# Adding the maxima's row inside the score matmuls of the first self pair, in place of a transfer into their stack

## The chip, the cores and the metric

The kernel runs on one core of a Trainium2 chip. The metric is device time in microseconds (us) of one execution; lower is better. Times inside an execution come from one profiled execution and count from the start of its span.

## The reference

A decoder layer on x of 8 batches x 128 tokens x 256 channels: windowed self-attention, cross-attention and a mixture of experts, each behind a layer norm and with a residual. The part that matters is the first one:

```python
def _forward(x, w_qkv, w_out, w_c1, w_c2):
    ...
    q = q * cos + _rotate_half(q) * sin
    k = k * cos + _rotate_half(k) * sin
    scores = jnp.einsum('bhqd,bhkd->bhqk', q, k) * scale
    ...
    keep = (rel >= 0) & (rel < window)
    scores = jnp.where(keep[None, None], scores, -jnp.inf)
    attn = jax.nn.softmax(scores, axis=-1)
    out = jnp.einsum('bhqk,bhkd->bhqd', attn, v)
    out = out.transpose(0, 2, 1, 3).reshape(B, S, EMB)
    return out @ w_out.T
...
x = x + _L0_attn_ref(_layernorm(x, axis=-1), ...)
x = x + _L0_xattn_ref(_layernorm(x, axis=-1), ctx_2048, ...)
x = x + _L0_ffn_ref(_layernorm(x, axis=-1), ...)
```

There are 16 heads of 16 channels.

## The kernel before

The eight batches are taken in four pairs (j = 0 to 3). Each pair passes three stages: self-attention, cross-attention, experts. In the steady state three pairs are in work at once, one in each stage, and the instructions of each engine are written out by hand in one order; engines meet only through semaphores. The first pair has nothing to be mixed with, so its self-attention runs nearly alone, from 8 to 60 us.

Self-attention of a pair needs the scores twice. fp32 products are made from bf16 parts: queries and keys are split into three bf16 parts, and transfers put the parts one under another into two stacks, `stack1[j][0]` (queries) and `stack1[j][1]` (keys), of 96 rows (`A_ROWS`), each head a slice of its own. First `self_max_scores` computes scores with queries on the partitions, in eight groups of four heads (two batches, four groups each), and VectorE takes the row maxima (`self_max`, L1725). `self_max_parts` negates the maxima and splits them into three bf16 parts, `self_turn_max` transposes them on TensorE (L675) into a PSUM bank, and ScalarE copies them to `mT1` (L1251): 48 rows (3 parts x 16 heads) x 256 queries. Then a transfer, issued on ScalarE's queue in `self_max_row` (L1247), puts `mT1` under the queries' stack as rows 96 to 98. The keys' stack has ones there, so the second computation of scores, transposed, with keys on the partitions (`self_exp_scores`, L690 and L694, 99 rows, `B_ROWS`), yields score minus maximum, and ScalarE's exponential (L1256) follows. L690 is a 512-column matmul that brings the mask. For pairs 2 and 3 the same transfer is issued by the sync queue.

The second computation goes in eight steps (c = 0 to 7): scores of four heads into one of two banks (bank 6, `MISC`, and bank 0), then the values product of the step before (`self_values`, L707, fp32), which waits for its exponential. Values of four steps gather in bank 7 (`DOWN`); ScalarE copies them to `o1` (L1262) after the fourth and the eighth, and the fifth values product waits for the first copy. `self_place` (L724) puts each head's output to its channels, VectorE divides (L1740, L1742), and the projection of the output (L735) follows. In the same stretch ScalarE and GpSimd split the keys of the first cross pair. After the first pair's second placing, TensorE goes to the maxima scores of pair 1 (L662, L666).

Between the turn of the maxima and the exponential scores stand eight matmuls whose result nobody reads (`keep_busy`, L640): 512 columns each, into bank 7, issued while TensorE waits for the transfer. There are other such groups later, which the change leaves alone.

Of the kernel before, what the change touches and what calls it, by code (L numbers as in the profile page):

```python
# [32 lines left out]
BF16 = mybir.dt.bfloat16  # L33
ALU = mybir.AluOpType
ACT = mybir.ActivationFunctionType
AX = mybir.AxisListType

P = 128
B, D = 8, 256
PAIRS = B // 2  # L40
H = 16
# [14 lines left out]
A_ROWS, B_ROWS = MAX_ROW, MAX_ROW + 3  # L56
# [7 lines left out]
UP0, UP1, MISC, DOWN = 4, 5, 6, 7  # L64
# [54 lines left out]
def wait(engine, sem, count):  # L119

    if count > 0:
        engine.wait_ge(sem, count)
# [46 lines left out]
def decoder(nc, x, ctx_in, mask, wqkv, wout, wq, wk, wv, bq, bk, bv, ebias, gate, w13, w2,  # L169
            cos, sin, keep_qk, keep_kq, ident, lower, out):  # L170
    with ExitStack() as stack:
        def sb(name, shape, dt=F32):
            return stack.enter_context(nc.sbuf_tensor(name, shape, dt))

        def sem(name):
            return stack.enter_context(nc.semaphore(name))
# [16 lines left out]
        id_f = sb("id_f", [P, P])  # L193
        id_b = sb("id_b", [P, P], BF16)
        lower_sb = sb("lower_sb", [P, E, E])


        x_in = sb("x_in", [P, 2, 2, D])
# [22 lines left out]
        mT1 = sb("mT1", [3 * H, D], BF16)  # L221
# [13 lines left out]
        stack1 = (stack1_own, stack1_second, stack1_own, stack1_own)  # L235
# [62 lines left out]
        consts = sem("consts")  # L298
# [30 lines left out]
        mrow1_ld = sem("mrow1_ld")  # L329
        scores_b1 = sem("scores_b1")  # L330
# [266 lines left out]
        def _(pe):  # L597
# [10 lines left out]
            def self_project(j, n):  # L608
                pe.wait_ge(xT1_sb, j + 1)
                if j == 0:  # L610
                    pe.wait_ge(ld_qkv[n], 16)
                elif j == 1:
                    pe.wait_ge(rope_read, 1 + n)
                elif n == 1:
                    pe.wait_ge(v1_ready, j + 1)
                elif j == 2:
                    pe.wait_ge(attn_ready, 1)
                else:
                    pe.wait_ge(x2_chain, x2_read(2 * (j - 3) + 1))
                for t in range(2):  # L620
                    for k in range(KT):
                        mm = pe.matmul(ps[:, (UP1, UP0)[n], D * t:D * (t + 1)],  # L622
                                       wqkv_sb[:, k, D * n + P * t:D * n + P * (t + 1)], xn1T[:, k, :],
                                       start=(k == 0), stop=(k == KT - 1))
                mm.then_inc(proj1, 1)
# [11 lines left out]
            def keep_busy(times, bank):  # L637

                for _ in range(times):
                    pe.matmul(ps[:, bank, :], id_b[:], keep_sb[:, 0].rearrange("p g s -> p (g s)"), start=True, stop=True)  # L640
# [30 lines left out]
            def self_turn_max(j):  # L671
                pe.wait_ge(mparts1_ready, j + 1)
                mT = ps[:, MISC, :].bitcast(BF16)
                for a in range(2):
                    mm = pe.transpose(mT[:, P * a:P * (a + 1)], mparts1[:, a], id_b[:])  # L675
                mm.then_inc(mT1_ps, 1)

            def self_exp_scores(j, c, banks):
                a, h0 = c // 4, 4 * (c % 4)
                if c == 0:  # L680
                    pe.wait_ge(mrow1_ld, 16 * (j + 1))
                    pe.wait_ge(mT1_sb, j + 1)
                    if j < 2:
                        pe.wait_ge(fill_ones[j], 1)
                elif c == 1 and j == 0:
                    pe.wait_ge(v1_ready, 1)
                elif c >= len(banks):
                    pe.wait_ge(exp1, 8 * j + c - len(banks) + 1)
                bank = ps[:, banks[c % len(banks)], :]
                pe.matmul(bank, id_b[:], keep_sb[:, 1].rearrange("p g s -> p (g s)"), start=True, stop=False,  # L690
                          skip_group_check=True)
                for n in range(4):
                    cols = slice(P * a, P * (a + 1))
                    mm = pe.matmul(bank[:, P * n:P * (n + 1)], stack1[j][1][0:B_ROWS, h0 + n, cols],  # L694
                                   stack1[j][0][0:B_ROWS, h0 + n, cols], start=False, stop=(n == 3),
                                   skip_group_check=True)
                mm.then_inc(scores_b1, 1)

# [305 lines left out]
            def body(i, has_experts, has_self, has_next):  # L1004
                j, s, f = i + 1, i + 2, i - 1
                for step in range(9):
                    if step == 0:
                        for u in LEAD[0]:
                            cross_max_scores(i, 0, u, u % 2)
                    if has_self and step < 8:  # L1010
                        self_exp_scores(j, step, (MISC,))
                    if has_next and step == 0:
                        self_turn(s)
                    if has_experts and step == 0:
                        cross_place(f, 1)
                    if has_self and step > 0:
                        self_values(j, step - 1)
                    if step > 0:
                        for u in LEAD[step]:
                            cross_max_scores(i, 0, u, u % 2)  # L1020
                    if has_next and step == 1:
                        self_project_v(s)
                    if has_next and step == 2:
                        self_project(s, 0)
                    if has_next and step == 4:
                        self_project(s, 1)
                    if has_self and step == 6:
                        self_place(j, 0)
                    if has_experts and step == 7:
                        experts_turn(f)  # L1030
                    if has_experts and step == 8:
                        experts_score(f)
# [46 lines left out]
            self_project_v(1)  # L1079
            for n in range(2):  # L1080
                self_project(1, n)
            pe.wait_ge(consts, 2)
            for c in range(8):
                self_max_scores(0, c)
            cross_project_keys(0)
            cross_project_values(0)
            self_turn_max(0)
            keep_busy(8, DOWN)
            for step in range(9):
                if step < 8:  # L1090
                    self_exp_scores(0, step, (MISC, 0))
                if step > 0:
                    self_values(0, step - 1)
                if step == 6:
                    self_place(0, 0)
# [14 lines left out]
            for step in range(9):  # L1110
                if step < 8:
                    self_exp_scores(1, step, (MISC,))
                if step > 0:
                    self_values(1, step - 1)
                for u in FIRST_STEPS[step]:
                    cross_max_scores(0, 0, u, u % 2)
                if step == 1:
                    self_project_v(2)
                if step == 2:
                    self_project(2, 0)  # L1120
                if step == 4:
                    self_project(2, 1)
                if step == 6:
                    self_place(1, 0)
# [89 lines left out]
        def _(act):  # L1214
# [30 lines left out]
            def self_max_row(j):  # L1245
                act.wait_ge(mT1_sb, j + 1)
                act.dma_start(stack1[j][0][MAX_ROW:B_ROWS], mT1[:]).then_inc(mrow1_ld, 16)  # L1247

            def self_turn_max(j):
                act.wait_ge(mT1_ps, j + 1)  # L1250
                act.copy(mT1[:], ps[0:3 * H, MISC, :].bitcast(BF16)[:, 0:D]).then_inc(mT1_sb, 1)  # L1251

            def self_exponential(j, c, banks):
# [71 lines left out]
            def second_batch(i, has_next):  # L1325
                for u in range(U):
                    exponential(i, 1, u, u % 2)
                if has_next:
                    self_turn_max(i + 2)
# [71 lines left out]
            self_high(1)  # L1401
            self_mid(1)
            self_turn_max(0)
            self_max_row(0)
            for c in range(8):
                self_exponential(0, c, (MISC, 0))
                if c == 1:
# [12 lines left out]
            cross_high(0, 0)  # L1420
            cross_mid(0, 0)
            self_turn_max(1)
            self_max_row(1)
            self_tokens(2)
# [219 lines left out]
        def _(dve):  # L1644
            v = nc.vector
# [253 lines left out]
            def body(i, has_experts, has_self, has_next):  # L1899
# [42 lines left out]
                for kind, u, pair in JOBS:  # L1942
                    if kind == "max":
# [9 lines left out]
            dve.wait_ge(ld_ident, 16)  # L1953
            dve.wait_ge(ld_keep, 32)
            v.tensor_copy(id_b[:], id_f[:]).then_inc(consts, 1)
            v.tensor_copy(keep_sb[:], keep_f[:].rearrange("p n (o s) -> p n o s", o=1).broadcast_to([P, 2, 4, P])
                          ).then_inc(consts, 1)
            self_norm(1)
# [145 lines left out]
```

## Time and profile before

| what | us |
|---|---|
| median of the runs (2) | 414.03 (413.16 to 414.91) |
| the profiled execution's own time | 410.95 |
| its span | 409.0 |
| TensorE matmul busy in the span | 326.9 (80%) |
| VectorE busy | 269.0 (66%) |
| ScalarE busy | 143.8 (35%) |
| GpSimd busy | 103.0 (25%) |
| mean granted TensorE clock, share of full | 0.924 |

Busy times are sums over the whole span, and the stages have different limits, so they tell little of one stage. The chain that ended last shows which work and which waits made up the time of a stretch. Matmul durations contain the passage through the array, so matmuls that follow closely overlap in the profile; what one costs is the distance of the starts. PE is TensorE's matmuls, PEld its weight loads, DVE VectorE, ACT ScalarE, POOL GpSimd, SPq and ACTq the issuing of transfers.

### The profile page before, as it was taken

Reading aid. Unit: us, or ns where it says so; the run is one execution under the profiler, and the core shown is the slowest. Engines: PE = TensorE matmul, PEld = TensorE weight load, DVE = VectorE, ACT = ScalarE, POOL = GpSimd, SP = SyncE. Lnnn points to the kernel's source line nnn. Section 1 sums busy time; section 2 is a strip of 40 time slices with the busy share of each in tenths; the row PEclk is TensorE's granted clock in tenths of the full one; section 3 lists DMA queues with packets and bytes.
Section 4 is the critical chain, followed back from the end, with each engine's and each line's share of the span. In section 5 each row is a group of like instructions: output and inputs, shape, how many; then the busy total and the mean of one; then the engine's idle time right before and its main releaser. Section 6 shows DMA issues by size and latency. Waiting matters only on the chain.

```text
span 409.0 us, 6725 instructions
## 1 busy us (share of the span) xinstructions
PE 326.9 (80%) x2564; PEld 205.1 (50%) x2583; DVE 269.0 (66%) x495; ACT 143.8 (35%) x226; POOL 103.0 (25%) x125
## 2 busy tenths in 40 slices
PE   2956786995689798689789779997774889979787
PEld 2734343652424365577333337873323556636676
DVE  5658558399654779668835778688377445533755
ACT  1212461333357334121475231224741323354221
POOL 2556332334020213253201201441010021200322
PEclk9977899999879899899999889999996879989999
DMA  7264414723563001562300002403000200000000
GB/s 227 50 145 122 126 41 83 246 88 104 163 167 129 4 0 48 136 181 78 103 5 2 4 0 106 130 16 89 4 2 0 106 2 0 5 26 2 0 14 14
DMA packets 30827, 28.27 MB, mean 69 GB/s; under 512 B 5932, under 2 KB 28172, under 8 KB 30668
## 3 DMA queue, kind: packets, MB, share of 16 engines
q1 hardware_dynamic: 28246, 26.83, 23.1%
q10 hardware_dynamic: 2550, 1.02, 1.1%
q8 instruction: 20, 0.33, 0.3%
q14 instruction: 11, 0.09, 0.1%
HBM read 13.63 MB, written 1.34 MB: 37 GB/s over the span
## 4 chain that ended last, share of the span: by engine, by line
PE 51%; DVE 22%; issue 10%; ACT 6%; DMA 5%; POOL 3%; SPq 2%; DVEq 0%; POOLq 0%; ACTq 0%
PE ps L948 14%; DVE max L1786 6%; PE ps L982 6%; PE ps L870 5%; ACT prob L1276 4%; PE ps L622 3%; PE ps L848 3%; PE ps L805 3%; PE ps L666 2%; DVE o1s L1740 2%; PE ps L707 2%; DVE max L1725 2%; PE ps L735 2%; DMA stack_q<-mT 1%; PE ps L891 1%
## 5 line engine op out<-in xcount | busy, mean ns | idle before, releaser
L1786 DVE TENSOR_REDUCE max<-ps 128x4 f32<-128x1024 f32 x64 | 76.9, 1219 | 32.4 <-PE ps L805 32.4
L1276 ACT ACTIVATE prob<-ps 128x1024 f32<-128x1024 f32 x64 | 63.8, 1026 | 55.1 <-PE ps L848 54.8
L948 PE MATMUL ps<-xn1T,w_sb 128*128 128x256 f32 (+1 forms) x360 | 75.1, 357 | 6.3 <-DVE u L1839 5.8
L948 PEld LDWEIGHTS ps<-xn1T,w_sb 128*128 128x128 f32 x360 | 60.8, 199 | 17.2 <-DVE u L1839 7.7
L1526 POOL TENSOR_TENSOR u_times_u<-u 128x256 f32<-128x256 f32 (+1 forms) x45 | 29.1, 648 | 106.7 <-DVE u L1839 64.6
L982 PE MATMUL ps<-w_sb,hT 128*128 128x256 f32 x144 | 40.7, 403 | 5.2 <-DVE hT L1848 5.2
L870 PE MATMUL ps<-prob,v 128*32 128x256 f32 x512 | 39.7, 398 | 3.3 <-ACT prob L1276 2.9
L1725 DVE TENSOR_REDUCE max<-ps 128x4 f32<-128x512 f32 x32 | 21.5, 688 | 22.0 <-PE ps L666 22.0
L1256 ACT ACTIVATE prob<-ps 128x512 f32<-128x512 f32 x32 | 19.0, 598 | 44.8 <-PE ps L694 44.8
L1312 ACT ACTIVATE tanh_u<-u 128x256 f32<-128x256 f32 (+1 forms) x45 | 16.7, 372 | 49.7 <-DVE u L1839 45.3
L1839 DVE TENSOR_TENSOR u<-ps,g_bc 128x512 f32<-128x512 f32 (+1 forms) x40 | 23.2, 580 | 14.1 <-PE ps L948 9.6
L982 PEld LDWEIGHTS ps<-w_sb,hT 128*128 128x128 f32 x144 | 25.0, 193 | 13.3 <-DVE hT L1848 8.4
L1497 POOL TENSOR_TENSOR rstd<-var_eps,minus_half 128x2 f32<-128x2 f32 x13 | 9.1, 701 | 62.8 <-DVE var_eps L1659 62.6
L1848 DVE SCALAR_TENSOR_TENSOR hT<-tanh_u,u_times_u 128x256 f32<-128x256 f32 (+1 forms) x45 | 20.6, 458 | 5.1 <-ACT tanh_u L1312 2.3
L1512 POOL TENSOR_TENSOR v<-v2t,m_col 128x128 f32<-128x128 f32 x16 | 5.9, 401 | 64.6 <-PE ps L870 64.6
L870 PEld LDWEIGHTS ps<-prob,v 128*32 128x32 f32 x512 | 11.3, 110 | 19.1 <-ACT prob L1276 9.0
L1740 DVE RECIPROCAL o1s<-ps 128x256 f32<-128x256 f32 x8 | 14.0, 1750 | 10.2 <-PE ps L724 10.2
L805 PE MATMUL ps<-stack_0k,stack_0q 64*128 64x256 bf16 x128 | 13.1, 290 | 7.8 <-DVE max L1786 5.9
L1807 DVE RECIPROCAL o2s<-ps 128x256 f32<-128x256 f32 x8 | 14.0, 1755 | 7.0 <-PE ps L891 7.0
L622 PE MATMUL ps<-xn1T,wqkv_sb 128*128 128x256 f32 x64 | 17.0, 418 | 0.7 <-ACT xn1T L1218 0.7
L690 PE MATMUL ps<-keep_sb,id_b 128*128 128x512 bf16 x24 | 10.4, 432 | 8.8 <-DMA stack_q<-mT 7.4
L848 PE MATMUL ps<-stack_1q,stack_1k 64*128 64x256 bf16 x128 | 13.2, 286 | 4.1 <-ACT prob L1276 1.6
(139 smaller groups left out, 493.4 us busy)
## 6 DMA issues: line engine op xcount, KB each, us to landing
g_bc<-d_gates SPq DMA_DIRECT2D x12, 256.0 KB, 3.9
stack_q<-parts SPq DMA_DIRECT2D x18, 128.0 KB, 2.4
stack_1q<-parts SPq DMA_DIRECT2D x18, 128.0 KB, 2.5
stack_1k<-parts SPq DMA_DIRECT2D x18, 128.0 KB, 2.5
stack_k<-parts SPq DMA_DIRECT2D x15, 128.0 KB, 2.4
stack_0k<-parts SPq DMA_DIRECT2D x12, 128.0 KB, 2.4
stack_0q<-parts SPq DMA_DIRECT2D x12, 128.0 KB, 2.6
w_sb<-in_w SPq DMA_DIRECT2D x1, 1536.0 KB, 7.7
```

Of the source, the lines that this page charges most:

```text
L622: mm = pe.matmul(ps[:, (UP1, UP0)[n], D * t:D * (t + 1)], wqkv_sb[:, k, D * n + P * t:D * n + P * (t + 1)], xn1T[:, k, :], start=(k == 0), ...
L805: mm = pe.matmul(ps[:, PAIR_BANKS[pair] + half, D * t:D * (t + 1)], stack2[p][0][rows, u, a, P * t:P * (t + 1)], stack2[p][1][rows, u, a, ...
L848: mm = pe.matmul(ps[:, PAIR_BANKS[pair] + half, D * t:D * (t + 1)], stack2[p][1][rows, u, a, P * t:P * (t + 1)], stack2[p][0][rows, u, a, ...
L870: mm = pe.matmul(ps[32 * n:32 * n + 32, PV, D * (g // 2):D * (g // 2 + 1)], windows[:, first:first + 32], prob[:, h % 8, D * t:D * (t + 1) ...
L948: mm = pe.matmul(ps[:, banks_of(i, batches).up[n % 2], D * w + cols.start:D * w + cols.stop], w13_sb[:, e, k, w, :], xn3T[:, k, cols], sta ...
L982: mm = pe.matmul(ps[:, banks_of(i, batches).down, D * a:D * (a + 1)], hT[:, n % 2, P * a:P * (a + 1)], w2_sb[:, e, :], start=(n == 0 and a ...
L1276: act.activation(prob[:, 2 * (u % 4):2 * (u % 4) + 2, :], ps[:, bank:bank + 2, :], ACT.Exp).then_inc(exp2, 1)
L1526: nc.gpsimd.tensor_tensor(u_times_u3[:, n % 2, cols], u13[:, n % 2, 0, cols], u13[:, n % 2, 1, cols], ALU.mult).then_inc(wu_ready, 1)
L1725: v.tensor_reduce(max1[:, a, h0:h0 + 4], ps[:, self_bank(j, c), :].rearrange("p (g s) -> p g s", g=4), AX.X, ALU.max).then_inc(max1_done, 1)
L1740: v.reciprocal(o1s[:], own[:, 1]).then_inc(o1_inverse, 1)
L1786: v.tensor_reduce(max2[:, a].rearrange("p t (j u) -> p j t u", j=2)[:, :, :, u], ps[:, bank:bank + 2, :].rearrange("p j (t s) -> p j t s", ...
L1839: ins = v.tensor_tensor(u13[:, n % 2, :, cols], src, gate_row.broadcast_to([P, 2, cols.stop - cols.start]), ALU.mult)
```

## The change

For pair 0 the maxima's row is not transferred into the stack. A new constant `head_row` (48 rows x 16 columns, bf16, 0 or 1) is made by VectorE from the identity: column h is 1 in the rows of head h's three maxima parts. In `self_exp_scores(0, c)` each head gets one more matmul: column h of `head_row`, repeated to 128 columns, is the stationary operand, and `mT1` of the batch is the moving one; it adds the negated maximum of each query to all keys. The stack matmul of pair 0 then has 96 rows instead of 99. TensorE waits for `mT1_sb` alone, not for the transfer and not for the ones rows. `self_max_row(0)` and `keep_busy(8, DOWN)` are left out. Pair 1 keeps its transfer; its count and a guard on `mT1`, which TensorE now reads during pair 0, are adapted. TensorE's wait for the constants counts one more.

```diff
+        head_row = sb("head_row", [3 * H, H], BF16)
...
             def self_exp_scores(j, c, banks):
                 a, h0 = c // 4, 4 * (c % 4)
                 if c == 0:
-                    pe.wait_ge(mrow1_ld, 16 * (j + 1))
+                    wait(pe, mrow1_ld, 16 * j)
                     pe.wait_ge(mT1_sb, j + 1)
-                    if j < 2:
+                    if j == 1:
                         pe.wait_ge(fill_ones[j], 1)
...
                 for n in range(4):
                     cols = slice(P * a, P * (a + 1))
-                    mm = pe.matmul(bank[:, P * n:P * (n + 1)], stack1[j][1][0:B_ROWS, h0 + n, cols],
-                                   stack1[j][0][0:B_ROWS, h0 + n, cols], start=False, stop=(n == 3),
+                    rows = A_ROWS if j == 0 else B_ROWS
+                    if j == 0:
+                        pe.matmul(bank[:, P * n:P * (n + 1)], head_row[:, h0 + n:h0 + n + 1].broadcast_to([3 * H, P]),
+                                  mT1[:, cols], start=False, stop=False, skip_group_check=True)
+                    mm = pe.matmul(bank[:, P * n:P * (n + 1)], stack1[j][1][0:rows, h0 + n, cols],
+                                   stack1[j][0][0:rows, h0 + n, cols], start=False, stop=(n == 3),
                                    skip_group_check=True)
...
-            pe.wait_ge(consts, 2)
+            pe.wait_ge(consts, 3)
...
             self_turn_max(0)
-            keep_busy(8, DOWN)
...
             def self_turn_max(j):
                 act.wait_ge(mT1_ps, j + 1)
+                if j == 1:
+                    act.wait_ge(scores_b1, 8)
...
             self_turn_max(0)
-            self_max_row(0)
...
             v.tensor_copy(id_b[:], id_f[:]).then_inc(consts, 1)
+            v.tensor_reduce(head_row[:], id_f[0:3 * H, 0:3 * H].rearrange("r (c h) -> r h c", c=3), AX.X, ALU.max
+                            ).then_inc(consts, 1)
```

TensorE's instructions from the turn of pair 0's maxima on, before the change (L675 the turn, L640 unread, L690 mask, L694 scores, L707 values):

```order
L675 MATMUL ps<-id_b,mparts 128x128 x2
L640 MATMUL ps<-keep_sb,id_b 128x512 x8
L690 MATMUL ps<-keep_sb,id_b 128x512
L694 MATMUL ps<-stack_q,stack_k 128x128 x4
L690 MATMUL ps<-keep_sb,id_b 128x512
```

The same place of the changed kernel, whose line numbers differ (L676 the turn, L691 mask, L697 maxima by head_row, L699 scores):

```order
L676 MATMUL ps<-id_b,mparts 128x128 x2
L691 MATMUL ps<-keep_sb,id_b 128x512
L697 MATMUL ps<-mT,head_row 128x128
L699 MATMUL ps<-stack_q,stack_k 128x128
L697 MATMUL ps<-mT,head_row 128x128
L699 MATMUL ps<-stack_q,stack_k 128x128
L697 MATMUL ps<-mT,head_row 128x128
L699 MATMUL ps<-stack_q,stack_k 128x128
L697 MATMUL ps<-mT,head_row 128x128
L699 MATMUL ps<-stack_q,stack_k 128x128
L691 MATMUL ps<-keep_sb,id_b 128x512
```

The eight unread matmuls are gone, and each step's four score matmuls have become eight that alternate.

ScalarE's instructions at the same place, before:

```order
L1243 CAST parts<-qk 128x1024
L1251 COPY mT<-ps 48x256
L1247 DMA stack_q<-mT 3x16x256
L1256 ACTIVATE prob<-ps 128x512 x2
```

And of the changed kernel:

```order
L1247 CAST parts<-qk 128x1024
L1257 COPY mT<-ps 48x256
L1262 ACTIVATE prob<-ps 128x512 x2
```

The issue of the transfer between the copy and the first exponentials is gone.

## Rows read from the trace of the kernel before

**Rows 1.** The page's chain that ended last, by engine, share of the span

```profile
PE 51%; DVE 22%; issue 10%; ACT 6%; DMA 5%; POOL 3%; SPq 2%; DVEq 0%; POOLq 0%; ACTq 0%
```

**Rows 2.** The chain in order of time: start us, us, what

```profile
40.69 0.30 PE ps L675 x2
41.02 0.38 ACT mT L1251
41.41 3.33 DMA stack_q<-mT
44.78 0.39 PE ps L690
...
56.27 1.11 PE ps L724 x8
...
70.33 0.40 PE ps L675 x2
```

**Rows 3.** Waits, 40 to 60 us: us in total, times, longest

```profile
PE ps L675 <- DVE mparts L1696: 3.3, 1, 3.3
...
PE ps L690 <- DMA stack_q<-mT: 2.1, 1, 2.1
```

**Rows 4.** Timeline: start us, us, engine, line, operation, names, shapes, count, idle before

```profile
41.03 1.67 PE L640 MATMUL ps<-keep_sb,id_b 128*128 128x512 bf16 x7
...
41.41 0.84 ACTq L1247 DMA_DIRECT2D stack_q<-mT  x1
...
46.08 0.65 PE L707 MATMUL ps<-prob,v 128*32 128x128 f32 x8 [0.24 <-ACT prob L1256]
...
46.67 0.61 PE L690 MATMUL ps<-keep_sb,id_b 128*128 128x512 bf16 x1
...
48.22 0.61 PE L690 MATMUL ps<-keep_sb,id_b 128*128 128x512 bf16 x1
...
49.92 0.39 PE L694 MATMUL ps<-stack_q,stack_k 99*128 99x128 bf16 x4 [0.16 <-ACT prob L1256]
...
50.59 0.39 PE L690 MATMUL ps<-keep_sb,id_b 128*128 128x512 bf16 x1
...
50.82 0.39 PE L694 MATMUL ps<-stack_q,stack_k 99*128 99x128 bf16 x4
...
51.56 0.43 PE L707 MATMUL ps<-prob,v 128*32 128x128 f32 x8 [0.35 <-ACT o L1262]
...
57.51 0.39 PE L666 MATMUL ps<-stack_1k,stack_1q 96*128 96x128 bf16 x4 [0.16 <-issue]
...
57.73 0.38 PE L662 MATMUL ps<-keep_sb,id_b 128*128 128x512 bf16 x1
```

**Rows 5.** Windows: from:to us, length, busy by engine, granted clock, DMA share, GB/s

```profile
44.70:46.10 1.40, 1.08 (x13) 0.67 (x13) 1.26 (x5) 0.67 (x2) 0.00 (x0) 1.00 0.35 99
46.20:49.50 3.30, 3.30 (x34) 1.47 (x33) 0.13 (x1) 1.63 (x4) 1.15 (x1) 0.50 0.31 74
49.60:57.40 7.80, 6.21 (x83) 3.20 (x78) 2.18 (x3) 5.29 (x10) 4.06 (x6) 1.00 0.26 69
...
70.10:73.40 3.30, 3.08 (x12) 2.72 (x13) 2.41 (x9) 0.69 (x2) 2.79 (x3) 0.50 0.38 109
```

**Rows 6.** Timeline, VectorE: its idle time ahead of 12.34, and two operations of other sizes

```profile
12.34 0.69 DVE L1711 TENSOR_TENSOR qk<-ps,cos_sb 128x512 f32<-128x512 f32 x1 [0.30 <-PE ps L622]
...
35.15 0.69 DVE L1725 TENSOR_REDUCE max<-ps 128x4 f32<-128x512 f32 x1 [0.27 <-PE ps L666]
...
35.88 0.18 DVE L1693 TENSOR_SCALAR mparts<-max 128x32 bf16<-128x32 f32 x1
```

**Rows 7.** Weight loads by line and shape: count, busy us, mean ns

```profile
L948 PEld LDWEIGHTS ps<-xn1T,w_sb 128*128 128x128 f32 x360 | 60.8, 199 | 17.2 <-DVE u L1839 7.7 <-issue 1.6 <-DVE u L1832 0.8
...
L967 PEld LDWEIGHTS ps<-id_f,gates 128*128 128x128 f32 x32 | 3.8, 190 | 0.1
```

**Rows 8.** Timeline, sync queue: the last transfer into pair 1's stack

```profile
40.61 0.61 SPq L442 DMA_DIRECT2D stack_1k<-parts  x1
```

## The prediction

> **What bounds the kernel now.** I read the chain of work that ended last first. By engine it is mostly TensorE and VectorE, with transfers at 5% [rows 1]. No single engine bounds the program: it is a chain through stages, and a stage that starts earlier moves all that hangs on it. Then I read the chain in order of time around the change [rows 2]. The reader is to see one transfer in it: the copy of the turned maxima by ScalarE starts at 41.02 us and takes 0.38, the transfer of that row into the score stack starts at 41.41, and TensorE's first exponential-score matmul (L690) comes at 44.78. The wait view says the same from the waiting side [rows 3]: L690 waited for this transfer alone, 2.1 us; the 1.67 us of unread matmuls (L640) fill the rest of the gap and hide it in that view. What TensorE does behind the wait is in the timeline [rows 4], and the clock that it was granted is in the view of windows [rows 5].
>
> **What is removed.**
> The transfer. Copy ends at 41.02 + 0.38 = 41.40, L690 starts at 44.78: 3.38 us. A hand-over from ScalarE to TensorE by semaphore stays; the nearest one in the same chain, from the turn to the copy (40.69 + 0.30 to 41.02), is 0.03, and I take 0.05. So the wait is worth 3.38 - 0.05 = 3.33 us, and TensorE can start at 41.45. What is late next there? The first scores write bank 6, which the copy itself frees, the stack rows had been read by the maxima before, and the ones rows are filled early; the second scores need only the values copy from long before. Nothing keeps TensorE from 41.45.
> The eight unread matmuls run 41.03 to 42.70, inside the wait: nothing saved while the wait is there, but left in place they would hold TensorE until 42.70, so 1.25 us of the 3.33 come from their going. What they may have been good for, the clock, is taken up below.
> The issue on ScalarE's queue, 0.84 us from 41.41 [rows 4]: ScalarE's next work are the exponentials, which wait for TensorE, so it is worth nothing now. After the change the first exponential can start near 42.2 (scores at 41.45, then 0.22 for the mask, 0.44 for eight matmuls and the passage of the last), and the issue would have stood in its way until 42.25; it is gone. The wait on the ones rows was met long before: nothing.
> One wait is moved, not added: for pair 1 ScalarE's copy now also waits for all eight exponential scores of pair 0, since TensorE now reads mT1. These end before the second placing at 56.27 and the copy follows the turn at 70.33 [rows 2]: nothing.
>
> **What is added.**
> One VectorE reduction that makes head_row, between the constants' copies ahead of the second norm, 48 partitions x 48 elements. No such row exists. Nearest below is the 32-element operation at 0.18 us, nearest above the 512-element reduction at 0.69 [rows 6]; by size it is near the first, I take 0.2. VectorE stands idle 0.30 us for TensorE at 12.34 [rows 6], behind the second norm, and that absorbs 0.2. With 0.69 it would cost 0.4. TensorE needs the result only after 41 us.
> 32 matmuls of 128 columns with their weight loads, four in each of eight steps. In the next maxima stage, at the full clock, a group of four 128-column matmuls starts at 57.51 and the next instruction at 57.73: 0.22 us, or 0.055 each, loads included. At the lower clock a 512-column matmul takes 0.61 instead of 0.39 [rows 4], 0.22 more, so one of 128 columns takes 0.055 more: 0.11 each. The lower bound is 0 (all under waits). The upper bound is the only repeated column in this trace, in fp32 (L967): its load takes 0.19 us, no more than other fp32 loads of 128 columns (0.199 at L948), so repeating a column is not slow there [rows 7]. Between 0 and 0.19 I take the value of the nearest row, the bf16 group: 8 x 4 x 0.055 = 1.76 us on TensorE.
> Of this, what lies under waits that TensorE has in this stage anyway? Before the first values it waits 0.24 for an exponential that depends on the first scores only: the second step's 0.22 vanishes there. Before the fourth and fifth step's work it waits 0.16 and 0.35 (for an exponential and for the copy of o1) [rows 4], where ScalarE's own work is what is late: together about 0.5. The waits behind the last scores follow from them and move with them. So 0.7 is hidden and 1.0 to 1.1 stays; I take 1.0.
> The Trainium skill (TensorE: Matmul & The Clock Gate, "Back-to-back issue gap") states about 81 ns per pair of load and matmul at N=128. By it, as an estimate, the 32 would be 2.6 us instead of 1.76 and 0.8 less would be won; the 0.055 of this trace decides.
>
> **The clock.** Granted is full speed (2.4 GHz) in 44.7 to 46.1, half (1.2 GHz) in 46.2 to 49.5, full again after [rows 5]. Before the fall TensorE had idled 3.3 us up to 40.69 and 2.1 us up to 44.78 [rows 3], with the unread matmuls between. At half speed steps start 46.67 and 48.22, 1.55 us apart. A free one at full speed is 0.90: 0.67 from L694 at 49.92 to L690 at 50.59, and 0.23 to the next L694 at 50.82 [rows 4]. Two steps and a bit at 0.6 more, less what ScalarE would then cause: 1.1 us. After the change TensorE starts at 41.45 and has no 2 us pause, so this fall may go; one may instead come from the pause up to 40.69, which stays and is followed by less work. I take half of 1.1 back: 0.55.
>
> **Sum.** -3.33 + 1.0 - 0.55 = -2.9 us at the end of this stage. Does it reach the end? Behind it the chain goes on without a transfer: the second placing of outputs at 56.27, then VectorE and TensorE by turns to pair 1's turn of maxima at 70.33 [rows 2]. The one thing that the scores of pair 1 at 57.51 need from elsewhere is their stack; its last transfer is issued at 40.61 [rows 8], over 13 us before. All later transfers are issued behind semaphores of this chain, so they move along. I take all of it. The profiled execution took 410.95 us (span 409.0 and 1.95 around it), so it would be 408.05. The median of the runs is 414.03, 3.1 above the profiled one; the forecast goes by the median: 414.03 - 2.9 = 411.1 us.
>
> **Rivals.**
> A, the forecast: the wait goes, the matmuls cost 0.055 each. With all or nothing of the clock's 1.1 this is 410.6 to 411.7.
> B, the clock is lower after the change than before in this stage. By the Trainium skill (same page, "Part 1: The HAM clock gate") throttled is the default and activity releases it, which speaks against leaving the eight out. Its price from rows: at half speed a step of scores and values is 1.55 + 4 x 0.11 = 1.99 against 0.90 + 0.22 = 1.12. Three steps at half speed lose 2.6. With none the stage would win 3.33 - 1.0 + 1.1 = 3.4, since before had its own low stretch; so -3.4 + 2.6 = -0.8, 413.2 us. For it: TensorE idles 3.3 us before 40.69 [rows 3] and that stays. Against it: the pause that the eight partly filled is itself gone; and with the eight the clock fell all the same.
> C, slower than before: weight loads from a repeated bf16 column or from 48 rows between 96-row ones don't hide under 128-column matmuls. Place: eight steps of this stage. Price with 0.19 us per load as for L967: 32 x 0.19 = 6.1, less 0.7 under waits, 5.4 against 3.33: +2.1, less 0.55: 415.6 us. It decides from (3.33 + 0.7 + 0.55) / 32 = 0.14 us each. Against it: repeated and plain fp32 loads take the same.
> D, the gain is absorbed behind the stage: a queue, a transfer of pair 1 or a clock level at another place in the span gives it back. Price: all of 2.9, 414.0 us. For it: the low stretch 70.1 to 73.4 [rows 5] follows a pause and need not fall as luckily. Against: the chain of rows 2 without transfers.
>
> **How the numbers follow.** A 0.6, B 0.2, C 0.07, D 0.13. The time is A's, 411.1 us. A's own ends are 410.6 and 411.7; the two runs of before differ by 1.75, which goes on both sides of a median (0.9) and widens it to 409.7 and 412.6; a gain of the full 3.33 + 1.1 with free matmuls would be 409.6, with run spread 408.7. Above, B with half of the spread is 413.8. So 408.7 to 413.8. Faster or slower by over 2% (8.3 us), which is about what a measurement of this kernel can tell from no change, is more than the whole wait: faster 0.02, same 0.96, slower 0.02 (C with more than its price).
>
> **What would show it.** In the new profile: no transfer in the chain between mT's copy and the first exponential scores; L691 at 41.4 to 41.6; each group of eight alternating matmuls 0.44 us long at full clock against 0.22; placing of the second half at 52.6 to 54.2 instead of 56.27; pair 1's turn of maxima as much earlier. Wrong would be: weight loads from head_row well over 0.1 us apart (C), a half-speed stretch of over 4 us between 41 and 53 (B), or placing over 2 us earlier but the end not (D).

## The result: 1.9% slower

| | before | after |
|---|---|---|
| median of the runs, us | 413.14 (10 runs) | 422.52 (11 runs) |
| lowest to highest | 407.26 to 415.58 | 416.71 to 427.83 |
| span of the profiled execution | 409.0 | 415.9 |
| mean granted TensorE clock | 0.924 | 0.904 |

The ratio of after to before is 1.0194, 95% interval 1.0118 to 1.0271. The ratio and its interval leave out, on both sides, the runs over 1.5% above the fastest of the same kernel, the medians do not. The forecast was 411.1 us, and the measured median lies 8.7 above the upper end of the range.

The chain by engine, from the page of after. TensorE's share is 57%, where it was 51% [rows 1]:

```profile
PE 57%; DVE 21%; issue 8%; ACT 5%; DMA 4%; POOL 3%; SPq 2%; DVEq 0%; POOLq 0%; ACTq 0%
```

The chain of after in order of time (start us, us, what) answers to [rows 2]:

```profile
36.49 0.37 ACT mT L1257
36.86 0.37 issue
...
42.40 0.54 PE ps L691
...
60.17 1.98 PE ps L729 x8
...
76.23 0.28 PE ps L676 x2
```

There is no transfer between the copy at 36.49 and the first scores: that wait is gone. But from the turn of the maxima (36.17, below) to the second placing of outputs (L729) it is 24.0 us, and it was 56.27 - 40.69 = 15.6. That is 8.4 us more in one stage. The stage began 4.5 us earlier than in the profile before, which is another matter, told with the third group of experiments; so at the second placing the changed kernel is 3.9 us late. By pair 1's turn at 76.23 it is 5.9 us late, as the placing and the maxima scores behind it still run at the low clock, and at the end of the span 6.9.

The timeline of TensorE in that stage answers to [rows 4] (start us, us, engine, line, operation, names, shapes, count, idle before):

```profile
36.17 0.28 PE L676 MATMUL ps<-id_b,mparts 128*128 128x128 bf16 x2
37.23 0.23 PE L697 MATMUL ps<-mT,head_row 48*128 48x128 bf16 x1 [0.78 <-ACT mT L1257]
37.39 0.23 PE L699 MATMUL ps<-stack_q,stack_k 96*128 96x128 bf16 x1
37.55 0.23 PE L697 MATMUL ps<-mT,head_row 48*128 48x128 bf16 x1
37.71 0.23 PE L699 MATMUL ps<-stack_q,stack_k 96*128 96x128 bf16 x1
...
40.01 0.42 PE L712 MATMUL ps<-prob,v 128*32 128x128 f32 x8
...
41.97 0.42 PE L712 MATMUL ps<-prob,v 128*32 128x128 f32 x8
...
47.50 0.65 PE L712 MATMUL ps<-prob,v 128*32 128x128 f32 x8
...
50.38 0.65 PE L712 MATMUL ps<-prob,v 128*32 128x128 f32 x8
```

The alternating matmuls (L697 by head_row, L699 by the stack) start 0.16 us apart, at the full clock, each kind alike. In the kernel before four score matmuls started 0.055 apart. (The trace lacks the record of the first mask matmul, L691, ahead of 37.23, so the 0.78 us of idle time there are too many.) From one values product (L712) to the next it is 1.96 us at full clock (40.01 to 41.97) and 2.88 at half (47.50 to 50.38), against 0.90 and 1.55 in the kernel before, whose step at full clock is this one (timeline, with 51.56 of [rows 4]):

```profile
51.92 0.39 PE L690 MATMUL ps<-keep_sb,id_b 128*128 128x512 bf16 x1
...
52.46 0.42 PE L707 MATMUL ps<-prob,v 128*32 128x128 f32 x8
```

So four added matmuls make a step 1.96 - 0.90 = 1.06 us longer, 0.27 for each: it is slow itself, and it makes its neighbour slow.

The windows of after answer to [rows 5] (from:to, length, busy time by engine, then granted clock, DMA share, GB/s):

```profile
34.00:42.20 8.20, 7.42 (x61) 4.79 (x60) 7.88 (x11) 3.23 (x6) 6.93 (x6) 1.00 0.62 174
42.50:65.00 22.50, 20.75 (x123) 9.16 (x125) 10.25 (x14) 8.49 (x14) 5.91 (x8) 0.50 0.30 64
65.90:75.00 9.10, 7.11 (x42) 4.30 (x42) 7.06 (x18) 0.62 (x1) 1.18 (x2) 0.98 0.42 85
```

The clock was at half for all of 42.5 to 65 us, where before it was low for 3.4 us of this stage. TensorE counts as busy 20.75 of these 22.5 us.

### The profile page after: what moved, and what is told of

It reads as the page before. It is cut to its first block, busy times and chain, and to the rows that moved or that the text cites. A ratio compares the mean times of both kernels' runs of the same rounds, so it can differ in the third digit from the quotient of the medians.

```text
span 415.9 us, 6772 instructions
## 1 busy us (share of the span) xinstructions
PE 338.4 (81%) x2587; PEld 210.0 (50%) x2607; DVE 271.0 (65%) x496; ACT 143.8 (35%) x226; POOL 103.1 (25%) x125
## 4 chain that ended last, share of the span: by engine, by line
PE 57%; DVE 21%; issue 8%; ACT 5%; DMA 4%; POOL 3%; SPq 2%; DVEq 0%; POOLq 0%; ACTq 0%
PE ps L953 14%; PE ps L987 7%; DVE max L1791 6%; PE ps L875 6%; ACT prob L1282 3%; PE ps L623 3%; PE ps L853 3%; PE ps L810 3%; PE ps L699 2%; PE ps L740 2%; PE ps L667 2%; PE ps L712 2%; PE ps L896 2%; PE ps L697 2%; PE ps L663 2%
## 5 line engine op out<-in xcount | busy, mean ns | idle before, releaser
L875 PE MATMUL ps<-prob,v 128*32 128x256 f32 x512 | 41.0, 411 | 3.3 <-ACT prob L1282 2.9
L1853 DVE SCALAR_TENSOR_TENSOR hT<-tanh_u,u_times_u 128x256 f32<-128x256 f32 (+1 forms) x45 | 20.5, 457 | 5.1 <-ACT tanh_u L1318 2.3
L699 PE MATMUL ps<-stack_q,stack_k 99*128 99x128 bf16 (+1 forms) x96 | 15.3, 244 | 1.1 <-issue 0.8
```

The source lines that it names most:

```text
L699: mm = pe.matmul(bank[:, P * n:P * (n + 1)], stack1[j][1][0:rows, h0 + n, cols], stack1[j][0][0:rows, h0 + n, cols], start=False, stop=(n ...
L875: mm = pe.matmul(ps[32 * n:32 * n + 32, PV, D * (g // 2):D * (g // 2 + 1)], windows[:, first:first + 32], prob[:, h % 8, D * t:D * (t + 1) ...
```

## The experiments

Medians are given with those of the kernel before in the same session, since sessions differ; the ratio is taken as in the result above, with its 95% interval. "Stage" is from pair 0's turn of maxima to its second placing, in the one profile of each kernel. In the profiles of after, e6, e8, e11, e12 and e13 the turn comes at 36 to 40 us, in the others at 41 to 43.

| run | median, us | before, us | ratio | stage, us |
|---|---|---|---|---|
| changed kernel | 422.52 | 413.14 | 1.0194 (1.0118 to 1.0271) | 24.0 |
| e1_pad96 | 409.68 | 412.04 | 0.9978 (0.9921 to 1.0036) | 14.3 |
| e2_grouped | 417.26 | 412.04 | 1.0038 (0.9983 to 1.0094) | 20.2 |
| e3_wide | 420.12 | 412.04 | 1.0217 (1.0152 to 1.0282) | 25.4 |
| e4_keep | 420.83 | 412.04 | 1.0185 (1.0100 to 1.0270) | 25.4 |
| e6_pad_keep | 409.62 | 411.85 | 1.0018 (0.9968 to 1.0067) | 15.1 |
| e7_pad64 | 420.94 | 411.85 | 1.0310 (1.0234 to 1.0387) | 25.4 |
| e8_pad65 | 412.43 | 411.85 | 1.0066 (1.0007 to 1.0125) | 17.7 |
| e9_nokeep | 415.36 | 411.85 | 1.0155 (1.0091 to 1.0219) | 18.4 |
| e10_all | 408.81 | 412.06 | 0.9979 (0.9928 to 1.0030) | 14.2 |
| e11_pad_low | 409.95 | 412.06 | 0.9983 (0.9948 to 1.0017) | 15.8 |
| e12_all_low | 407.97 | 412.06 | 1.0025 (0.9975 to 1.0074) | 17.3 |
| e13_before_low | 409.00 | 412.06 | 0.9954 (0.9914 to 0.9994) | 15.5 |

### Why the matmuls are 0.16 us apart

**e1_pad96.** All operands of a score group get 96 rows.

```diff
-        mT1 = sb("mT1", [3 * H, D], BF16)
+        mT1 = sb("mT1", [A_ROWS, D], BF16)
-        head_row = sb("head_row", [3 * H, H], BF16)
+        head_row = sb("head_row", [A_ROWS, H], BF16)
...
-head_row[:, h0 + n:h0 + n + 1].broadcast_to([3 * H, P])
+head_row[:, h0 + n:h0 + n + 1].broadcast_to([A_ROWS, P])
...
-act.copy(mT1[:], ps[0:3 * H, MISC, :]
+act.copy(mT1[:], ps[0:A_ROWS, MISC, :]
...
+            v.memset(head_row[:], 0.0).then_inc(head_fill, 1)
```

> The changed kernel, but head_row and mT1 have 96 rows, the lower 48 zero, so that all matmuls of a score group have 96 rows; order, targets and the repeated column stay. Theory T1 (a change of the number of rows between neighbours, 48 and 96, keeps the next weights from loading under the running matmul): starts of the alternating matmuls 0.055 us apart at full clock instead of 0.16, a score step 0.66 instead of 1.50, second placing of pair 0 16 us or less after the first mask matmul (changed kernel 23), the time 6 to 10 us under the changed kernel and at or under the kernel before. Rival T2 (two neighbours add into the same PSUM columns): nothing changes, 0.16. Rival T3 (the repeated column loads slowly): nothing changes, 0.16.

Measured: 409.68 us, 12.8 under the changed kernel, more than the 6 to 10 expected. The stage takes 14.3 us. TensorE's timeline of e1_pad96 in a step at the full clock:

```profile
49.73 0.39 PE L692 MATMUL ps<-keep_sb,id_b 128*128 128x512 bf16 x1
49.95 0.22 PE L698 MATMUL ps<-mT,head_row 96*128 96x128 bf16 x1
50.01 0.22 PE L700 MATMUL ps<-stack_q,stack_k 96*128 96x128 bf16 x1
50.07 0.22 PE L698 MATMUL ps<-mT,head_row 96*128 96x128 bf16 x1
50.12 0.22 PE L700 MATMUL ps<-stack_q,stack_k 96*128 96x128 bf16 x1
```

Starts are 0.055 us apart, as forecast, with the repeated column and with neighbours that add into the same PSUM columns. That excludes the rivals T2 and T3: what they name was left in place, and the effect went. The weight loads show the overlap: here the load for the stack matmul at 50.01 starts at 49.96, under the matmul before it, while in the changed kernel load and matmul of a pair start together (39.85 both).

**e2_grouped.** In each step the four head_row matmuls stand ahead of the four stack matmuls; rows as in the changed kernel.

```diff
-                for n in range(4):
-                    cols = slice(P * a, P * (a + 1))
-                    rows = A_ROWS if j == 0 else B_ROWS
-                    if j == 0:
+                cols = slice(P * a, P * (a + 1))
+                rows = A_ROWS if j == 0 else B_ROWS
+                if j == 0:
+                    for n in range(4):
                         pe.matmul(...)
+                for n in range(4):
                     mm = pe.matmul(...)
```

> The changed kernel, but in each step the four 48-row matmuls come first and then the four 96-row ones. T1: 0.055 us within each four and one gap of about 0.16 at the change between them, a step about 0.77 us at full clock, the time 5 to 9 us under the changed kernel. T2 (same PSUM columns one after the other): the same, since neighbours now write different columns; only a gap at the change of rows speaks for T1. T3 (repeated column): the four 48-row ones stay 0.16 apart and only the 96-row ones come to 0.055.

Its timeline, first scores, at the full clock:

```profile
43.58 0.39 PE L691 MATMUL ps<-keep_sb,id_b 128*128 128x512 bf16 x1 [0.46 <-ACT mT L1258]
43.90 0.40 PE L697 MATMUL ps<-mT,head_row 48*128 48x128 bf16 x4
44.22 0.40 PE L700 MATMUL ps<-stack_q,stack_k 96*128 96x128 bf16 x4
44.46 0.38 PE L691 MATMUL ps<-keep_sb,id_b 128*128 128x512 bf16 x1
```

From the mask matmul (128 rows) to the 48-row ones it is 0.32 us, and from these to the stack's another 0.32, where the kernel before has 0.22 for either kind; from the stack's to the next mask it is 0.24. So two changes of rows are left in a step instead of eight, and each costs 0.1. The stage still takes 20.2 us in this profile, as its clock was at half from 44.9 us on; but the profiled execution, at 422.61 us, is the slowest of the twelve, which begin at 410.38 with a mean clock of 0.925 instead of 0.898. How long the low clock lasts in a usual execution of this kernel isn't shown. The median of 417.26 stands between the two kernels, as T1 expects; the expected gain of 5 to 9 us was 5.3.

**e3_wide.** The stationary operand is written out, 48 x 128 a head, instead of a repeated column.

```diff
+head_wide = g_bc[0:3 * H, 0:4].bitcast(BF16).rearrange("p e (h s) -> p (e h) s", s=P)
...
-head_row[:, h0 + n:h0 + n + 1].broadcast_to([3 * H, P])
+head_wide[:, h0 + n, :]
```

> The changed kernel, but the stationary operand is a written-out constant of 48 rows x 128 columns a head (made early by ScalarE), not one column repeated. T3: starts 0.055 us apart at least for the 48-row ones, time several us under the changed kernel. T1 and T2: 0.16 as in the changed kernel, and the time within 1 us of it.

Measured: 420.12 us in four runs, 2.4 under the changed kernel where 1 had been allowed, and 0.16 us apart. T3 falls a second time, by the spacing.

**e7_pad64 and e8_pad65.** The same padding with 64 and with 65 rows instead of 96, to find what counts as a change.

```diff
-        head_row = sb("head_row", [A_ROWS, H], BF16)
+        head_row = sb("head_row", [64, H], BF16)
```

> head_row and mT1 of 64 rows instead of 48 or 96, the lower 16 zero. If any difference in the number of rows between neighbours (64 and 96) breaks the overlap, or if the border lies between 64 and 96: starts 0.16 us apart at full clock (0.22 at half) and the time near the changed kernel. If 48 was odd for being no multiple of 32 with 96: 0.055.

> head_row and mT1 of 65 rows, one more than the run before. If any difference of rows between neighbours (65 and 96) breaks the overlap: 0.16 us apart. If it is a border at 64 rows (neighbours on the same side of it overlap, as the 128-row mask matmul and the 99-row scores do in the kernel before): 0.055 at full clock, 0.107 at half, and a time like the padded kernel's.

TensorE's timelines, first of e7_pad64, then of e8_pad65, both at the half clock:

```profile
47.36 0.28 PE L698 MATMUL ps<-mT,head_row 64*128 64x128 bf16 x1
47.58 0.29 PE L700 MATMUL ps<-stack_q,stack_k 96*128 96x128 bf16 x1
47.80 0.29 PE L698 MATMUL ps<-mT,head_row 64*128 64x128 bf16 x1
```

```profile
47.32 0.31 PE L698 MATMUL ps<-mT,head_row 65*128 65x128 bf16 x1
47.42 0.31 PE L700 MATMUL ps<-stack_q,stack_k 96*128 96x128 bf16 x1
47.53 0.31 PE L698 MATMUL ps<-mT,head_row 65*128 65x128 bf16 x1
```

One row decides: 0.22 us apart with 64 rows beside 96, 0.107 with 65. So it isn't a difference in the number of rows, but whether the neighbour lies on the other side of 64. With 65 rows neighbours of 65, 96 and 128 rows overlap. The Trainium skill (TensorEngine Tiling (Array Packing), "Key Properties") says that a change of the tiling mode drains TensorE, and among its modes ("Available Configurations") are some for 128 rows and some for 64; the two runs agree, if an operand of up to 64 rows runs in the mode for 64. The mechanism inside the engine is that page's; the border at 64 and the 0.1 us are these runs'. The same skill's 81 ns per load and matmul of 128 columns (TensorE: Matmul & The Clock Gate, "Back-to-back issue gap") is met by neither: 55 ns on one side of 64, 160 across it.

The time of e8_pad65 is not like the padded kernel's, as had been expected: 412.43 us against 409.68, and its stage takes 17.7 us. In its profile this wait stands in the stage, and the clock falls in it and is at half from 45.8 to 52.6 us:

```profile
46.33 0.66 PE L713 MATMUL ps<-prob,v 128*32 128x128 f32 x8 [2.99 <-ACT o L1269]
```

e6_pad_keep, below, shows what is behind such a wait. So 65 rows bring the spacing back; that they are as good as 96 for the time isn't shown.

### What the unread matmuls do

**e4_keep.** The changed kernel, eight unread matmuls put back.

```diff
             self_turn_max(0)
+            keep_busy(8, DOWN)
```

> The changed kernel with the eight unread matmuls put back ahead of the exponential scores. If the loss is the clock that they kept (T4): the low stretch of some 23 us shrinks to 4 us or so and the time falls to that of the kernel before. If the low clock comes from the spacing of the alternating matmuls (T1 to T3): the low stretch stays over 15 us, spacing stays 0.16, and the time is 0 to 2 us over the changed kernel, since the scores start 1.2 us later.

Windows of e4_keep:

```profile
42.60:45.60 3.00, 3.00 (x19) 1.49 (x17) 2.76 (x8) 0.60 (x1) 0.28 (x1) 1.00 0.86 182
46.20:60.60 14.40, 14.40 (x91) 5.66 (x87) 0.19 (x1) 4.68 (x9) 5.20 (x7) 0.50 0.23 57
```

420.83 us against 422.52, and the clock is at half from 46.2 to 60.6. The clock then stays low to 62.9, 17.0 us in all, where it was low for 23.8 in the changed kernel and about 20.5 in e3_wide and e7_pad64, which lack the eight. So they may put the fall off, but they give no time back here: the stage is 1.4 us longer, and the low clock comes with the widely spaced matmuls all the same. In e1_pad96, without the eight, the mean clock of 42 to 60 us was 0.85.

**e6_pad_keep.** The padded kernel with the same line put back.

> The padded kernel (head_row and mT1 of 96 rows) with the eight unread matmuls put back. If leaving them out costs clock: its low stretch around pair 0's scores gets shorter and the time falls by up to 1 us under the padded kernel. If they only hold TensorE (scores start 1.2 us later, clock alike): 0.5 to 1.5 us over the padded kernel, near the kernel before.

409.62 us against 409.68: by the medians neither reading. In its profile the clock is full from 34 to 66 us, with a turn at 36.95, where e8_pad65, with a turn at 36.39 and without the eight, falls to half; one profile each, so this is a hint that they hold the clock and no more. Its timeline shows why an earlier start is worth little there:

```profile
43.96 1.15 POOL L1548 TENSOR_TENSOR qk<-qk,parts 128x512 f32<-128x512 f32 x1
...
45.15 0.62 ACT L1301 CAST parts<-qk 128x512 bf16<-128x512 f32 x1 [1.88 <-POOL qk L1548]
...
46.16 0.58 ACT L1270 COPY o<-ps 128x512 f32<-128x512 f32 x1
...
46.88 0.43 PE L713 MATMUL ps<-prob,v 128*32 128x128 f32 x8 [1.99 <-ACT o L1270]
```

TensorE waits 1.99 us for ScalarE's copy of o1, ScalarE had waited 1.88 for GpSimd's subtraction of the cross keys, and GpSimd had been busy with the fills up to then. GpSimd has a time of its own in this stage, and a pair 0 that comes earlier meets it; in e8_pad65 ScalarE waits 2.92 us for the same subtraction.

**e9_nokeep.** The kernel before without the eight; this is the other part of the change alone.

```diff
             self_turn_max(0)
-            keep_busy(8, DOWN)
```

> The kernel before without the eight unread matmuls, the other part of the change alone; the transfer and the 99-row scores stay. If they hold the clock: the half-speed stretch in pair 0's scores gets longer than in the kernel before, 1 to 3 us slower. If they do nothing for it: within 0.5 us of before.

415.36 us, 3.5 over the kernel before (1.55% by the ratio), more than expected. The chain of e9_nokeep:

```profile
42.40 5.15 DMA stack_q<-mT
...
47.59 0.61 PE ps L690
...
50.07 0.54 PE ps L690
...
51.62 0.54 PE ps L690
```

The clock fell at 43.8 us, in the pause, and was at half to 53.8 (0.54 of full in the mean of 45.2 to 54.7; 0.82 in the 9.5 us from the first scores of the kernel before, where it fell at 46.1). In this profile the transfer took 5.15 us instead of 3.33 as well, and made the pause longer. So in the kernel before, where a pause of 2 us for the transfer follows, leaving the eight unread matmuls out costs time, and the clock is the likely reason; how much of the 3.5 us is the clock, and how much the transfer, one profile doesn't tell.

### Two lengths of a small VectorE operation, and the versions built on it

The turn of pair 0's maxima comes at 36 us in some profiles and at 41 in others. The timelines of before and of after, ahead of it:

```profile
35.88 0.18 DVE L1693 TENSOR_SCALAR mparts<-max 128x32 bf16<-128x32 f32 x1
36.04 2.13 POOL L1537 TENSOR_TENSOR parts<-qk,parts 128x1024 bf16<-128x1024 f32 x1 [1.15 <-ACT parts L1243]
36.09 2.12 DVE L1694 SCALAR_TENSOR_TENSOR mrest<-max,mparts 128x32 f32<-128x32 f32 x1
...
38.25 2.16 DVE L1695 CAST mparts<-mrest 128x32 bf16<-128x32 f32 x1
```

```profile
35.47 0.19 DVE L1699 SCALAR_TENSOR_TENSOR mrest<-max,mparts 128x32 f32<-128x32 f32 x1
35.70 0.18 DVE L1700 CAST mparts<-mrest 128x32 bf16<-128x32 f32 x1
...
36.26 2.12 POOL L1542 TENSOR_TENSOR parts<-qk,parts 128x1024 bf16<-128x1024 f32 x1 [1.16 <-ACT parts L1247]
```

The two VectorE operations have 32 elements a partition. They take 0.19 us when they come ahead of GpSimd's 1024-element subtraction, and 2.12 and 2.16 when it, or the fill after it, runs beside them. In the profiles of before, e1, e2, e3, e4, e7, e9 and e10 they were long, in those of after, e6 and e8 short. Which it is hangs on some 0.6 us in the stage ahead (36.09 against 35.47), and, it seems, on the clock there: over 32 to 34 us it was 0.92 to 0.98 in the profiles of after, e6 and e8, and 0.50 in all others. It moves the turn by some 4 us, which can explain as much spread between executions of one kernel, and it made the changed kernel's profiled execution shorter (417.86 us against a median of 422.52). The Trainium skill (SBUF — State Buffer, "Who interferes with whom") has VectorE and GpSimd share a port that one of them holds for a whole instruction. For the operation with two inputs at 36.09 the trace agrees: it takes 2.12 us, and ends at 38.21, just after GpSimd's, which had started first and takes 2.13 (to 38.17).

**e10_all** takes e1_pad96 and adds the row by matmul for pairs 2 and 3 too; **e11_pad_low** takes e1_pad96 and lets GpSimd wait for the maxima parts; **e12_all_low** does both; **e13_before_low** is the kernel before with that wait alone.

```diff
-                    if j == 0:
+                    if j != 1:
                         pe.matmul(bank[:, P * n:P * (n + 1)], head_row...
...
             self_rest(1)
+            pool.wait_ge(mparts1_ready, 1)
             self_low(1)
```

> The padded kernel (head_row and mT1 of 96 rows), with the maxima's row added by matmul for pairs 2 and 3 too, whose transfers go; pair 1 keeps its own. If the idea pays once the matmuls overlap: TensorE's wait of 2.7 us for the transfer of pairs 2 and 3 goes, 1.8 us of matmuls a pair come, 1 us a pair stays: 1 to 3 us under the padded kernel. If other work of those stages is late next, no difference from the padded kernel.

> The padded kernel, and GpSimd's third-part subtraction of pair 1 waits for VectorE's maxima parts of pair 0. In the profiles so far these VectorE operations of 32 elements take 2.1 us each where GpSimd's tensor operation runs beside them, and 0.19 where they come ahead of it. If that is the cause of the two lengths: 0.19 each in every run, the turn of the maxima 4 us earlier where it was late, the spread of the runs smaller and the median 1 to 3 us under the padded kernel (some is given back, since GpSimd's keys' part for ScalarE comes later). If not: lengths as before.

> Both: maxima by matmul for pairs 0, 2 and 3 with 96 rows, and GpSimd waits for the maxima parts. If the two gains are independent: 2 to 6 us under the padded kernel, the fastest so far, 1 to 2% under the kernel before. If one takes the other's place: like the better of the two.

> The kernel before, with GpSimd's subtraction waiting for VectorE's maxima parts and nothing else. If the length of those operations has nothing to do with the change: 1 to 4 us under the kernel before, with VectorE's two operations at 0.19 us each. If the order on GpSimd costs as much as it gives: no difference.

In e12_all_low the small operations are short and GpSimd comes after them (timeline):

```profile
36.59 0.19 DVE L1698 SCALAR_TENSOR_TENSOR mrest<-max,mparts 128x32 f32<-128x32 f32 x1
...
36.82 0.18 DVE L1699 CAST mparts<-mrest 128x32 bf16<-128x32 f32 x1
...
37.30 2.13 POOL L1540 TENSOR_TENSOR parts<-qk,parts 128x1024 bf16<-128x1024 f32 x1 [1.93 <-DVE mparts L1700]
```

So they are in e11_pad_low and e13_before_low. The spread shrank as expected: 405.69 to 409.37 over the 12 runs of e12_all_low, 408.47 to 411.17 for e11_pad_low, 406.35 to 411.53 for e13_before_low, against 407.22 to 415.61 for the 12 of e10_all, which lacks the wait, and 404.50 to 416.35 for 35 runs of before. The gain in the median is there for the kernel before (3.1 us, ratio 0.9954, interval 0.9914 to 0.9994), and not over the padded kernel (409.95 against 409.68, where 1 to 3 less were expected): probably the later GpSimd gives it back there, as in e6_pad_keep. e10_all has none of the waits for a transfer of the maxima's row in pairs 2 and 3, which were 5.3 us in sum before; its median is 0.9 under the padded kernel, its ratio the same. The wait was exchanged for matmuls and for others' waits. e12_all_low has the lowest median, 4.1 under before and 1.7 under the padded kernel, where 2 to 6 were expected, but its ratio is 1.0025, interval 0.9975 to 1.0074. Medians and ratios order e12 and e13 in opposite ways: all twelve runs of e12 lie below the median of before (412.06), but before also has quick executions, down to 404.50, and the ratio weighs each against these. So both show less spread and a lower median, and no version is shown to be clearly faster than before; the nearest is e13_before_low, by half a per cent in the ratio.

## Why the prediction was wrong

**The added matmuls.** The step that failed is the price of 0.055 us for each, taken from "the value of the nearest row, the bf16 group". The row was of four matmuls with equal rows; the added ones have 48 beside 96, and that breaks the overlap of load and matmul. The price was 0.27 each at full clock, since the neighbour pays too: 1.06 a step and 8.5 in eight steps, where the prediction had 1.76. The upper bound of 0.19 for one was below the truth, because it held the load of one instruction for all that an instruction can cost. Rival C named the place, and "from 48 rows between 96-row ones" among its causes, and its point of decision (0.14 each) was passed; it got 0.07, as the argument against it looked at its other cause, the repeated column, alone. That cause was indeed none (e3_wide). That the border is at 64 was in none of the rows.

**The clock.** The prediction took back 0.55 us of 1.1. Instead the clock was at half for 22.5 us. A step in it costs 2.88 us against 1.96, so the five to six steps that ran low lost some 5 us. Rival B had the sign, but held the missing unread matmuls guilty; e4_keep shows that with them it is still low for 17.0 us. With rows of 96 the low stretch shrinks (in e1_pad96 it ends at 47.2), so it followed from the spacing, as far as one profile of each can show; e2_grouped, with less of it, had a long low stretch too, in its slowest execution. In the kernel before, the unread matmuls do matter (e9_nokeep), which the prediction doubted.

**The sum.** Spacing: forecast step 1.12 at full clock, measured 1.96, 0.84 more in each of eight, 6.7 us. Clock: some 5. Together 11.7, less what went under waits; measured, the stage took 24.0 against the forecast 15.6 - 2.9 = 12.7, 11.3 more. The fit is rough: the first placing alone took 0.9 more at the half clock (1.91 us against 1.01), and the forecast had left 0.55 of low clock in. One sum of the range was also wrong in itself: B with half of the spread is 413.2 + 0.9 = 414.1, not 413.8; the measured median lies far above both.

**The wait.** Right: the transfer left the chain, and scores start behind the copy. The first mask matmul isn't in the trace of the changed kernel; in that of e1_pad96 it starts 0.04 us behind the copy's end, after 0.46 of idle time. e1_pad96 is the forecast kernel as it was meant: its stage is 1.3 us shorter than before, where 2.9 had been forecast, and its median 2.4 lower, ratio 0.9978 with an interval that holds 1. So even with the matmuls at the forecast price the gain was overestimated by about half. The term that failed there is the 0.55 us of clock taken back. The first mask matmul of e1_pad96 already runs at the half clock:

```profile
42.39 0.61 PE L692 MATMUL ps<-keep_sb,id_b 128*128 128x512 bf16 x1 [0.46 <-ACT mT L1258]
```

The clock fell at 40.4 us, in the pause ahead of the turn, and was low for 5.7 us of this stage, where it was 3.4 before. The prediction had named that pause as the place where a fall might come instead. Where the turn comes early, GpSimd's own schedule, which the prediction didn't look at beyond the fills, takes a part as well (e6_pad_keep).

**head_row.** 0.35 us instead of 0.2, absorbed: VectorE's idle time ahead of the rope went from 0.30 to 0.19.

**Does it reach the end.** It did: 3.9 us late at the second placing, 5.9 at pair 1's turn, 6.9 at the end. A gain was carried too: in the profile of e6_pad_keep the second placing comes at 52.03, 4.2 us earlier than before, and the span of 404.8 is 4.2 shorter.

## What to carry to other kernels

When a small matmul is put between larger ones, look at its number of rows: up to 64 (48 and 64 were measured) beside over 64 costs 0.1 us at each change, for both neighbours, and rows of zeros up to 65 or 96 bring the close spacing back. A bound from one instruction's own duration is no bound: ask what it does to the instruction beside it. And where a stage's length jumps between executions, look for a short operation that has two durations; which of them comes may hang on half a microsecond elsewhere.

## What was not expected of the hardware

The border at 64 rows: 0.22 us apart with 64 beside 96, 0.107 with 65, at the half clock. The half clock through 22.5 us (42.5 to 65) of spaced matmuls was not expected either. And a 32-element VectorE operation of 0.19 us that takes 2.12 beside a GpSimd operation. What in the spaced stretch lets the clock fall was not tried and stays open: e2_grouped, with 48-row fours and a denser order, also ran its stage at half in its one profile, that of its slowest execution.
